# Router's tanh ahead of a weight cast, and the routing's first steps between low halves, in a feed-forward / attention / feed-forward block

### What is the reference?

```python
def ffn(hs):                                   # twice, before and after the attention
    scores = sigmoid(hs @ gate_weight.T)       # 16 experts in 4 groups
    choice = scores + bias
    group_scores = sum(top_k(choice.reshape(T, 4, 4), 2)[0], -1)
    # the 2 best groups, in them the 6 best experts
    topk_idx = top_k(where(in_best_groups, choice, 0), 6)[1]
    w = scores[topk_idx]; w = w / (sum(w) + 1e-20) * 2.5
    out = sum over e of comb[:, e] * ((silu(hs @ gate[e].T) * (hs @ up[e].T)) @ down[e].T)
    return out + (silu(hs @ sg.T) * (hs @ su.T)) @ sd.T

x = x + 0.5 * ffn(layernorm(x))
x = x + attention(layernorm(x))                # a linear recurrence with decay
x = x + 0.5 * ffn(layernorm(x))
```

### Which lines change?

ScalarE: the tanh (`route(False)`) moves ahead of the cast of piece 2; the first silu and the scores' `sigmoid` move ahead of the cast of piece 3; the cast of piece 5 moves ahead of `it_high(1)`. VectorE: the routing begins after the low half of piece 1. After its first five operations (to the group scores) come the low half of piece 2, product 0 and the low half of piece 3; ahead of its last operations come, beside product 1 which was there, `it_low(0)` and the low half of piece 4. The routing of the second feed-forward gets an empty call at the new place. TensorE's order, GpSimd's and the DMA queue's stay. All the work stays the same.

```diff
             h_high(False)
             piece_high(1)
+            route(False)
             piece_high(2)
-            route(False)
-            piece_high(3)
             silu(0)
             sigmoid(False)
+            piece_high(3)
             silu(1)
             it_high(0)
             piece_high(4)
+            piece_high(5)
             it_high(1)
             silu(2)
-            piece_high(5)
             piece_high(6)
             silu(3)
...
-            def route(again, early, midway, later):
+            def route(again, early, grouped, midway, later):
...
                 step(nc.vector.tensor_reduce(gs.rearrange("p t g -> p (t g)"), sums, AX_X, ALU.max))
+                grouped()
                 so_far()
...
             piece_low(1)
-            piece_low(2)
-            piece_low(3)
-            product(0)
-            route(False, lambda: None, lambda: None, lambda: product(1))
-            it_low(0)
-            piece_low(4)
+
+            def two_lows():
+                piece_low(2)
+                product(0)
+                piece_low(3)
+
+            def first_tokens():
+                product(1)
+                it_low(0)
+                piece_low(4)
+
+            route(False, lambda: None, two_lows, lambda: None, first_tokens)
             it_low(1)
...
-            route(True, lambda: None, lambda: product(STEPS_1), first_steps)
+            route(True, lambda: None, lambda: None, lambda: product(STEPS_1), first_steps)
```

### What does the profiler show before the change?

The page is one execution under the profiler, slowest core; times in us unless marked ns, Lnnn a source line. Parts: engine busy times, 40 slices in busy tenths (PEclk is TensorE's granted clock), DMA queues, the critical chain, the costliest instruction groups (busy, mean ns, idle before and its releaser), DMA issues.

```text
span 127.3 us, 2365 instructions; the slowest of 8 cores (125.2 to 127.3 us)
## 1 busy us (share of the span) xinstructions
PE 117.0 (92%) x860; PEld 107.1 (84%) x860; DVE 85.7 (67%) x180; ACT 66.4 (52%) x124; POOL 44.8 (35%) x54
## 2 busy tenths in 40 slices
PE   5983999999999999998998996998899999999991
PEld 5873999999999999998987895765589888998991
DVE  0675799876967776667877899999467763440451
ACT  4455558196666466857395589916027324132330
POOL 4010000157055326433398437979200042133100
PEclk9999599999999999999999999999999999999999
DMA  3899981786567536796000000000000000000001
GB/s 95 197 277 279 310 296 19 208 256 176 148 157 232 214 88 171 180 276 277 8 0 0 0 0 0 8 0 3 0 0 0 5 0 0 0 0 0 5 0 41
DMA packets 4187, 12.50 MB, mean 98 GB/s; under 512 B 592, under 2 KB 1232, under 8 KB 4048
## 3 DMA queue, kind: packets, MB, share of 16 engines
q1 hardware_dynamic: 3888, 12.19, 32.6%
q10 hardware_dynamic: 288, 0.16, 0.4%
HBM read 12.22 MB, written 0.13 MB: 97 GB/s over the span
## 4 chain that ended last, share of the span: by engine, by line
PE 41%; issue 18%; POOL 14%; DVE 10%; ACT 7%; DMA 7%; SPq 1%; POOLq 0%; DVEq 0%
POOL sil L427 12%; DMA raw<-in_w 7%; PE G L1194 5%; PE U L1194 5%; PE Y L1129 4%; PE Y L1131 3%; PE Y L1130 3%; PE G L1198 2%; PE U L1198 2%; DVE raw L1030 2%; PE T L1210 2%; ACT L506 2%; PE U L1129 2%; PE U L1131 2%; PE U L1130 2%
## 5 line engine op out<-in xcount | busy, mean ns | idle before, releaser
L427 POOL TENSOR_TENSOR sil<-sil,cb 128x512 f32<-128x512 f32 (+1 forms) x11 | 16.9, 1542 | 39.4 <-ACT sil L561 21.7
L782 DVE TENSOR_TENSOR w_lo<-raw,w_hi 128x1024 fp32r<-128x1024 f32 (+2 forms) x21 | 22.9, 1104 | 2.7 <-ACT w_hi L553 2.7
L1129 PE MATMUL Y<-w_hi,turned_sb 128*128 128x256 f32 x75 | 21.7, 290 | 0.8 <-DVE w_lo L782 0.4
L1130 PE MATMUL Y<-w_hi,turned_sb 128*128 128x256 f32 x75 | 20.9, 279 | 0.0
L1131 PE MATMUL Y<-w_lo,turned_sb 128*128 128x256 f32 x75 | 20.9, 279 | 0.0
L553 ACT CAST w_hi<-raw 128x1024 fp32r<-128x1024 f32 (+2 forms) x20 | 19.0, 973 | 2.8 <-DMA raw<-in_w 2.8
L578 ACT CAST turned_sb<-T 128x512 fp32r<-128x512 f32 (+2 forms) x21 | 11.3, 540 | 11.5 <-PE T L1210 8.3
L803 DVE TENSOR_TENSOR T<-sil,U 128x512 f32<-128x512 f32 (+1 forms) x14 | 8.9, 638 | 10.2 <-POOL sil L427 10.0
L1129 PEld LDWEIGHTS Y<-w_hi,turned_sb 128*128 128x128 f32 x75 | 14.2, 189 | 1.4 <-issue 0.9
L1129 PE MATMUL U<-h_hi,w_hi 128*128 128x256 f32 x50 | 14.9, 298 | 0.0
L1130 PE MATMUL U<-h_hi,w_lo 128*128 128x256 f32 x50 | 14.6, 293 | 0.0
(11 more groups left out here) (203 smaller groups left out, 271.7 us busy)
## 6 DMA issues: line engine op xcount, KB each, us to landing
raw<-in_w SPq DMA_DIRECT2D x15, 512.0 KB, 5.2
aw<-in_aw SPq DMA_DIRECT2D x1, 1280.0 KB, 10.7
raw<-in_w SPq DMA_DIRECT2D x3, 384.0 KB, 6.9
raw<-in_w SPq DMA_DIRECT2D x3, 256.0 KB, 3.4
cst<-in_consts SPq DMA_DIRECT2D x1, 514.5 KB, 7.6
x<-in_x ACTq DMA_DIRECT2D x1, 128.0 KB, 3.4
x<-in_x SPq DMA_DIRECT2D x1, 128.0 KB, 3.2
power_t<-in_decay_rows SPq DMA_DIRECT2D x1, 128.0 KB, 7.5
```

Of the source, the lines that this page charges most:

```text
L427: nc.gpsimd.tensor_tensor(by, by, weight, ALU.mult).then_inc(scaled_done, 1)
L782: nc.vector.tensor_tensor(piece(w_lo, i), raw[:, i % RAW, 0:n], piece(w_hi, i).bitcast(F32), ALU.subtract).then_inc(lo_done, 1)
L1129: nc.tensor.matmul(out, m_h, w_h, start=first, stop=False)
L1130: nc.tensor.matmul(out, m_l, w_h, start=False, stop=False)
```

### How long did it take before?

| | |
|---|---|
| median of 3 runs | 129.08 us (128.81 to 129.4) |
| the profiled execution | 129.41 us |
| its span, slowest core (core 1) | 127.3 us |
| spans of the eight cores | 125.2 to 127.3 us |
| busy: TensorE, VectorE, ScalarE, GpSimd | 92%, 67%, 52%, 35% |
| PEclk in the slice from 12.7 to 15.9 us, core 1 | 5 tenths (9 in the others) |

### What was predicted before the run?

The prediction took the matmul stream, started late by the tanh, as the bound, with VectorE next; gains of 0.9 us on full-clock cores and 1.8 to 2.6 us on others gave 1.5 to 2 us: 127.5 us, range 126.5 to 128.6 us.

### What happened to the run time?

Faster: a run takes 1.5% less time than it did.

The changed kernel takes 127.18 us (median of 6 runs, 126.98 to 127.42) against 129.24 us before (6 runs, 128.72 to 130.69). The ratio is 0.9849 with a 95% interval of 0.982 to 0.9878: 1.5% faster, 2.06 us by the medians. The forecast was 127.5 us, with a range of 126.5 to 128.6 us. Some runs of these kernels fall in a slower state (near 139 us in the runs beside most of the experiments, with cores at a mean clock of about 0.83), and every ratio and comparison here leaves them out.

What follows compares the result with a forecast made beforehand.

Steps and rivals of the forecast that it cites:

- TensorE starts 1.8 us earlier on the slowest core: First feed-forward: with the tanh ahead of piece 2's cast, turned scores and up products start near 10.4 us, about 1.8 us earlier.
- VectorE is the next limit, and its first routing steps of 0.93 us fit its idle time of 1.41 us: VectorE ahead of piece 2's low half: routing steps fill the gap, second down product's operand comes about 0.9 us earlier.
- Full-clock cores gain 0.9 us, the others 1.8 to 2.6 us: Whole block: 0.9 us gained where the clock never fell; elsewhere 1.8 us, up to 2.6 us if the clock stays up.
- the lower mean clock of 0.987: Cores such as core 1 after the idle gap: mean clock 0.987 over 127.3 us, about 1.6 us of lost matmul time.
- Moving the later low halves costs nothing: VectorE: piece 4's low half moves ahead of the routing's end at no cost, paid for by the head start.
- The shift lasts to the end: Rest of the block: every engine but TensorE has spare time, so the earlier start should last.
- the 1.5 to 2 us of the sum: Device time, set by the slowest core: its end falls from 127.3 us to 125.2 to 125.8 us.
- The way to no gain that was named: Third step's operands delayed by weights' DMA or routing, TensorE waits, clock falls later; near 129.2 us; chance of same time 0.13.

### Why was the prediction right?

**The main cause.** In the kernel before, the router's tanh stood in ScalarE's list behind a weight cast that still waited for its DMA. This one place held up two engines: TensorE stood idle for 1.1 to 2.0 us ahead of its long matmul stream, and VectorE idled ahead of the next low half with no scores to route. The change moves the tanh forward and lets VectorE do the first routing steps in that idle time. The operand that the second down product waits for is ready 1.0 us earlier (12.49 to 11.49 us after the cast of piece 1 began, mean of the cores), four cores no longer spend part of the stretch at half clock (their granted clock from 12.5 to 16 us was 0.51 to 0.69, and is 1.00 on every core now), and the kernel went from 129.24 to 127.18 us. With the tanh moved alone it took 128.30 us (ratio 0.9942); with VectorE's new places and ScalarE's old order, the tanh behind the cast, it took 129.2 us (ratio 1.0005); with both, and only the later low halves put back, 127.45 us (0.9893). The tanh alone is worth about 0.75 us, VectorE's places alone nothing, and VectorE's places on top of the tanh, together with ScalarE's other moves, about another 0.85 us or more. What ScalarE's other moves (the first silu and the `sigmoid` ahead of piece 3's cast, piece 5's cast earlier) give by themselves was not measured.

**TensorE starts 1.8 us earlier on the slowest core.** Right. The idle time ahead of the turning of the scores, 2.00 us on core 1 and 1.11 to 2.00 us on the eight cores, is gone on all of them: TensorE goes straight from its gate products to the scores, since the tanh needs only the first tile of these products and runs while TensorE works on the others. Measured from the cast of piece 1, the up products of core 1 start at 2.30 us instead of 3.88, 1.6 us earlier, and the mean of the eight cores is 1.5 us (3.70 to 2.23). On core 1 that is less than 2.00 us because the gate products end 2.1 us after the start of that cast now and 1.7 us before, the cast having started earlier against them.

A queue that takes its work strictly in order is what makes such a place costly. The Trainium skill, in "PSUM — Partial Sum Buffer", section "Engine vs sequencer instructions", says that the queues of ScalarE, VectorE and GpSimd are strictly first in, first out. The trace agrees: before, the tanh ran at 11.80 us, right behind a cast that had waited 1.32 us for its DMA, although TensorE had ended the gate products more than a microsecond earlier.

**VectorE is the next limit, and its first routing steps of 0.93 us fit its idle time of 1.41 us.** Right. On core 1 the steps run from 9.95 to 10.87 us, ahead of a low half that starts with no wait, and the chain behind them comes 1.0 us earlier. Without this step the gain ends early: with the tanh alone, `it_low(1)` was ready at 12.36 us, hardly earlier than before (12.49 us), although TensorE had started 1.5 us sooner. TensorE's head start was lost in waits, on every core 0.84 to 0.86 us of it at the first down product for a low half from VectorE. On six cores another 0.22 to 0.85 us went to the first silu, which ScalarE still ran behind a weight cast; the full change moves that silu forward too.

**Full-clock cores gain 0.9 us, the others 1.8 to 2.6 us.** By the turning of the weights the full-clock cores gained 1.1 us (14.17 to 13.04 us after the cast of piece 1 began) and the others 2.1 us (15.11 to 13.04). One term was too large: the lower mean clock of 0.987 was put at about 1.6 us of lost matmul time, but these cores turned the weights only 0.94 us later than the others (15.11 against 14.17), and their spans were 0.7 us longer. The operand of the second down product was ready at the same time on both (12.5 us), and the full-clock cores had waits of 0.16 to 0.65 us at the first down product which the others did not show; so part of the lost matmul time replaced waiting. In the kernel before, the granted clock from 12.5 to 16 us was 0.51 on core 1, the 1.2 GHz level, and its matmuls came 213 ns apart instead of 118 ns. After the change, no core's mean clock was below 0.998 in six runs. With five thrown-away matmuls in the idle time of the kernel before and nothing moved, the clock of that stretch was 1.00 on core 1 and the kernel ran about 0.5 us faster (ratio 0.9961, interval 0.9922 to 1.0). Of ten runs of the kernel before on one chip, the two in which no clock fell took 128.39 and 128.49 us and the other eight 129.17 us in the mean, 0.7 us more; with the tanh alone moved, no clock fell in ten runs. So the idle time does bring the clock down. Its share of the 2 us is the least certain number here, an estimated 0.5 to 0.7 us with an interval that reaches from 0 to 1 us.

The Trainium skill, in "TensorE: Matmul & The Clock Gate", section "HAM oscillation — how this bites in real kernels", describes this pattern: TensorE waits for data, its clock is halved, and the next work starts slow. The trace agrees in kind, with 0.51 after 2.00 us of idle time on core 1; the waits in the section's example are longer, about 3 to 5 us, and here the clock fell on cores idle for 1.57 to 2.00 us.

**Moving the later low halves costs nothing.** Right, and it brings nothing either: with them put back, the weights were turned at 12.96 us against 13.04 us after the start of the cast of piece 1, and the kernel took 127.45 us.

**The shift lasts to the end.** Right. The spans' mean fell from 126.6 us (cores whose clock fell) and 125.9 us (the others) to 124.6 us, 2.0 and 1.3 us, so nothing was given back in the later stages. The slowest core fell from 127.3 to 125.3 us, inside the forecast 125.2 to 125.8 us. The predicted time was 0.3 us too high: the 2.06 us gained lie just above the 1.5 to 2 us of the sum, from which the forecast time had taken about the lower end. That the sum came so close is in part luck: the full-clock cores gained more than the 0.9 us given to them, and the clock cost less than its 1.6 us.

**The way to no gain that was named** (weights' DMA or routing delaying the third step's operands, and the clock falling later) did not come about. TensorE does wait there on some cores: 0.25, 0.33 and 0.77 us at the gate or up products of step 2 on three of the eight, and at the second down product on every core for 0.2 to 0.4 us (on core 1 its first matmul starts 0.33 us after the one ahead of it, where 0.12 us is usual). The clock stays at 1.00 through it.

### What carries over to other kernels?

Look in each in-order queue for a small operation that another engine waits for and that stands behind an instruction still waiting for a DMA: its own inputs may be long there. When it is moved forward, ask at once which engine limits next, and move that engine's dependent work into the idle time that the early result opens; here the early tanh alone gave about 0.75 of the 2 us, and VectorE's new places with ScalarE's old order gave nothing. Compare cores and runs from a common event such as the start of a cast, since DMA landings shift all times by more than the effect.

### What was unexpected?

- The same kernel and run held cores with two clocks. Before, the cores whose clock fell had been idle for 1.57 to 2.00 us, those that kept it for 1.11 to 1.50 us. In the kernel with VectorE's new places alone the order was less clean: a core idle for 1.67 us kept its clock and one idle for 1.58 us lost it. So idle times of this size don't decide it by themselves.
- A matmul of f32 data, 128 by 128, was two instructions and 0.23 us for each product (20 of them took 4.6 us). Fillers for an idle time of 2 us were thus worse than the gap: 1.5% slower.
- With the gap filled for 1.15 us, the cores 4 to 7 showed clocks of 0.81 to 0.93 from 16 to 40 us (6 and 7 longer), in the middle of busy matmuls. The fillers are not the cause: in every run of the kernel before on that chip, too, the lowest mean clock of a core was 0.950 to 0.978. What caused it was not found.
